# First attention: paired output products, scaled latent probabilities, one merged score tile

### Which function is being tuned?

```python
q = rope(h @ w_q); k = rope(h @ w_k); v = h @ w_v          # k, v: 8 heads, each for 4 heads of q
lk = rope((h @ w_lq) @ w_lk); lv = h @ w_lv                # 32 latent heads
attn = softmax(causal(q @ k.T * SCALE)) @ v
lat = softmax(causal(q @ lk.T * SCALE)) @ lv
x = x + ga * (attn @ w_o + lat @ w_lo)
```

### What was edited?

The output products of a head's two units are summed in PSUM, and one accumulation takes both, with the factor of the grouped unit. For that the latent probabilities are multiplied on ScalarE, row by row, by the ratio of the two totals, ahead of their transposes. The 128-column score tiles of both units are made by one product of 256 columns in the grouped unit's step, which needs the latent keys then; VectorE masks the latent half in the grouped step, once the first transposed part is out. The masking step multiplies by -SCALE and takes the minimum, so that the separate negation is gone and each exponential waits for its own tile. Queries, latent keys and their weights come a step earlier, output weights are loaded in the next step, and the first steps are laid out anew with a step more. The gates' rows are spread by one ScalarE instruction where four of VectorE did it. A call that kept TensorE busy in step 0 is gone.

```diff
 SCORE_BANK = [(1, 384), (2, 0), (1, 0), (0, 0)]
 SCORE_ORDER = (2, 0, 3, 1)
+UNIT_BANK = [(2, 256), (2, 0), (1, 0), (0, 0)]
+UNIT_ORDER = (2, 1, 0, 3)
...
-    LAG = 3
+    LAG = 4
     DIRECT = 4
-    FIRST_STEP = -2
-    STEPS = range(FIRST_STEP, U + LAG)
-    WS, QS = 4, 4
+    FIRST_STEP = -3
+    STEPS = range(FIRST_STEP, U + 3)
+    WS, QS, OS = 4, 3, 3
...
-        g, step = (0, s - FIRST_STEP) if s < UB else divmod(s, UB)
-        if step == 0:
+        g, step = divmod(s, UB) if s >= UB else (0, None)
+        if step == 0 or s == FIRST_STEP:
             found.append(("vT", g, 0))
-        if step == 1:
+        if step == 1 or s == FIRST_STEP + 1:
             found.append(("v", g, 0))
         if step in (1, 2):
             found += [("lv", g, 2 * (step - 1) + t) for t in range(2)]
+        elif step is None:
+            found += [("lv", 0, t) for t in {-1: (0, 1), 0: (2,), 1: (3,)}.get(s, ())]
+        if (s + 3) % K == 0 and (s + 3) // K < HEADS:
+            found.append(("q", (s + 3) // K, 0))
         if (s + 2) % K == 0 and (s + 2) // K < HEADS:
-            found.append(("q", (s + 2) // K, 0))
-        if (s + 2) % K and (s + 1) // K < HEADS:
-            found.append(("lk", (s + 1) // K, 0))
-        if s == FIRST_STEP or (s + 3) % UB == 0 and 0 < (s + 3) // UB < GROUPS:
+            found.append(("lk", (s + 2) // K, 0))
+        if (s + 3) % UB == 0 and (s + 3) // UB < GROUPS:
             found.append(("k", (s + 3) // UB, 0))
         return found
 
+    def products(s):
+
+        h, second = divmod(s - LAG, K)
+        if not 0 <= h < HEADS:
+            return []
+        if h == HEADS - 1:
+            return [] if second else [(h, t) for t in range(TB)]
+        return [(h, 2 * second + t) for t in range(2)]
+
 
     order = [("lq", 0, 0)]
     for s in STEPS:
-        order += [("wo", s - LAG, t) for t in range(TB) if 0 <= s - LAG < U] + items(s)
+        order += [("wo", h, t) for h, t in products(s)] + items(s)
...
         s = g * UB
-        piece_steps[s - 2].append(("lk", g, 0))
+        piece_steps[s - 3].append(("lk", g, 0))
     for h in range(1, HEADS):
-        piece_steps[max(K * h - 4, FIRST_STEP)].append(("q", h, 0))
+        piece_steps[max(K * h - 5, FIRST_STEP)].append(("q", h, 0))
     for u in range(U):
-        piece_steps[u].append(("wo", u, 0))
+        piece_steps[u + 1].append(("wo", u, 0))
...
-        kT, v, qT = sc.split("kT", [P, S]), sc.split("v", [P, TB, HD]), sc.split("qT", [P, 2, S])
-        lkT, lv = sc.split("lkT", [P, S]), sc.split("lv", [P, TB, GH * HD])
+        keysT, v, qT = sc.split("keysT", [P, K, S]), sc.split("v", [P, TB, HD]), sc.split("qT", [P, 2, S])
+        lv = sc.split("lv", [P, TB, GH * HD])
...
-        oT = sc.split("oT", [P, 2, S])
-        mx, neg = (sc.sb(n, [P, 2, TB]) for n in ("mx", "neg"))
-        total, inv = (sc.sb(n, [P, 4, TB]) for n in ("total", "inv"))
+        oT = sc.split("oT", [P, OS, S])
+        neg, total, inv, inv_latent, ratio = (sc.sb(n, [P, slots, TB]) for n, slots in (
+            ("neg", 2), ("total", 4), ("inv", 4), ("inv_latent", 2), ("ratio", 2)))
+        ratio_sum = sc.sb("ratio_sum", [P, 1])
...
-                act.wait_ge(neg_done, u + 1)
                 for i in tiles:
+                    act.wait_ge(masked, TB * u + (0, 2, 1, 3).index(i) + 1 if u % K else TB * u + UNIT_ORDER.index(i) + 1)
                     row = prob[:, u % 2, SCORE_AT[i]:SCORE_AT[i] + (i + 1) * P]
-                    act.activation(row, row, ACT.Exp, bias=neg[:, u % 2, i:i + 1], scale=SCALE,
+                    act.activation(row, row, ACT.Exp, bias=neg[:, u % 2, i:i + 1], scale=-1.0,
                                    accum_out=total[:, u % 4, i:i + 1]).then_inc(exp_done, 1)
...
-                if u >= 2:
-                    act.wait_ge(proj_done, use["wo", u - 2, TB - 1])
-                act.activation(oT.hi[:, u % 2, :], ps_o, ACT.Copy).then_inc(o_hi, 1)
+                if u >= OS:
+                    act.wait_ge(proj_done, use["wo", (u - OS) // K, TB - 1])
+                act.activation(oT.hi[:, u % OS, :], ps_o, ACT.Copy).then_inc(o_hi, 1)
+
+            def scale_latent(u):
+
+                if not exists(u) or u % K == 0:
+                    return
+                act.wait_ge(ratio_done, u // K + 1)
+                for i in range(TB):
+                    row = prob[:, u % 2, SCORE_AT[i]:SCORE_AT[i] + (i + 1) * P]
+                    act.activation(row, row, ACT.Copy, scale=ratio[:, u // K % 2, i:i + 1]).then_inc(scaled, 1)
...
                 turning = [item for item in items(s - 1) if is_rope(item)]
-                exponentials(s, SCORE_ORDER[:2])
+                exponentials(s, UNIT_ORDER[:2])
...
-                exponentials(s, SCORE_ORDER[2:])
+                exponentials(s, UNIT_ORDER[2:])
+                for item in items(s):
+                    if item[0] == "gate":
+                        spread_gate(item)
...
                 if alone:
                     swap(items(s)[0])
                 split_pieces(s)
-                for item in items(s):
+                first_v = [item for item in items(s)[:1] if item[0] == "v"]
+                for item in first_v:
+                    high(item)
+                scale_latent(s)
+                for item in items(s)[len(first_v):]:
                     if is_rope(item) and not alone:
                         swap(item)
                     elif item[0] in ("v", "lv"):
...
             def maxima(u, tiles):
                 for n in tiles if exists(u) else ():
-                    i = SCORE_ORDER[n]
-                    bank, at = SCORE_BANK[i]
-                    dve.wait_ge(scored, TB * u + max(n + 1, 2))
+                    second = u % K
+                    i = ((0, 2, 1, 3) if second else UNIT_ORDER)[n]
+                    bank, at = UNIT_BANK[i]
+                    at += P if second and i == 0 else 0
+                    dve.wait_ge(scored, scored_by(u) + (n if second else (1, 3, 3, 4)[n]))
                     dve.sem_inc(dve_waits, 1)
                     dve.tensor_tensor_reduce(prob[:, u % 2, SCORE_AT[i]:SCORE_AT[i] + (i + 1) * P],
                                              ps_s[:, bank, at:at + (i + 1) * P], k["mask"][:, S - (i + 1) * P:S],
-                                             1.0, LOWEST, ALU.add, ALU.max, mx[:, u % 2, i:i + 1]).then_inc(masked, 1)
-
-            def negative(u):
-                if exists(u):
-                    dve.wait_ge(masked, TB * (u + 1))
-                    dve.tensor_scalar(neg[:, u % 2], mx[:, u % 2], -SCALE, None, ALU.mult).then_inc(neg_done, 1)
+                                             -SCALE, -LOWEST, ALU.add, ALU.min, neg[:, u % 2, i:i + 1]).then_inc(masked, 1)
 
             def inverse(u):
                 if exists(u):
                     dve.wait_ge(exp_done, TB * (u + 1))
-                    dve.reciprocal(inv[:, u % 4], total[:, u % 4]).then_inc(inv_done, 1)
+                    h = u // K
+                    if u % K == 0:
+                        dve.reciprocal(inv[:, h % 4], total[:, u % 4]).then_inc(inv_done, 1)
+                    else:
+                        dve.reciprocal(inv_latent[:, h % 2], total[:, u % 4]).then_inc(latent_inv, 1)
+                        dve.wait_ge(latent_inv, h + 1)
+                        wait(dve, scaled, TB * (h - 1))
+                        dve.tensor_tensor_reduce(ratio[:, h % 2], total[:, (u - 1) % 4], inv_latent[:, h % 2], 1.0, 0.0,
+                                                 ALU.mult, ALU.add, ratio_sum[:]).then_inc(ratio_done, 1)
...
+            def accumulate(h, t):
+
+                item = ("wo", h, t)
+                total_to = acc if h * K < U - DIRECT else x
+                dve.wait_ge(inv_done, h + 1)
+                dve.wait_ge(proj_done, use[item])
+                dve.wait_ge(bank_free, use[item] - 1)
...
@@ -740,29 +786,32 @@
             for s in STEPS:
                 before = items(s - 1)
                 short = bool(before) and before[-1][0] == "lk"
-                maxima(s, () if short else (0, 1))
+                first = s % K
+                maxima(s, () if short else range(first, 2))
                 if before:
                     out_of_psum(before[-1])
-                maxima(s, (0, 1, 2, 3) if short else (2, 3))
-                negative(s)
-                if s - LAG == U - 1:
-                    next_norm.rows_vector(dve, last_unit)
+                maxima(s, range(first if short else 2, 4))
+                if s == STEPS[-1]:
+                    next_norm.rows_vector(dve, last_head)
                     break
-                accumulate(s - LAG, 0)
-                accumulate(s - LAG, 1)
+                found = products(s)
+                for h, t in found[:1]:
+                    accumulate(h, t)
                 if s >= U:
                     o_low(s - 2)
                 pT_low(s - 1, 0)
-                accumulate(s - LAG, 2)
-                accumulate(s - LAG, 3)
```

(138 more changed lines are left out.)

5 lines of the change are left out of this document (2 added, 3 removed).

### Where does the old version spend its time?

How to read it: one execution, slowest core, us unless ns; L and a number is a source line. 1 busy time by engine, 2 the same in 40 slices (tenths; PEclk the granted TensorE clock), 3 DMA queues, 4 the chain that set the end, 5 groups by cost and what they waited for, 6 DMA issues and landing times. The chain is left out here.

```text
span 1109.8 us, 17579 instructions; the slowest of 8 cores (1102.6 to 1109.8 us)
## 1 busy us (share of the span) xinstructions
PE 1040.1 (94%) x5453; PEld 874.9 (79%) x5453; DVE 788.5 (71%) x1806; ACT 668.2 (60%) x1538; POOL 654.3 (59%) x511
## 2 busy tenths in 40 slices
PE   3989999999989999999998999999989987999987
PEld 2778888888878888888887888888757776888765
DVE  5358877887887788788788678768875354555557
ACT  4557755765665576567566557656557236667454
POOL 3656945764674576467467546736539427687353
PEclk9999999999999999999999999999999889999989
DMA  8212322142132214114121211311124035565561
GB/s 249 66 29 58 106 58 76 50 122 67 40 106 58 76 48 123 61 47 124 42 81 51 76 29 40 86 39 49 39 74 123 10 94 143 145 175 146 146 204 44
DMA packets 76673, 94.22 MB, mean 85 GB/s; under 512 B 5699, under 2 KB 40387, under 8 KB 76582
## 3 DMA queue, kind: packets, MB, share of 16 engines
q1 hardware_dynamic: 76582, 93.10, 29.5%
HBM read 92.56 MB, written 0.26 MB: 84 GB/s over the span
## 5 line engine op out<-in xcount | busy, mean ns | idle before, releaser
L551 ACT ACTIVATE a_prob<-a_prob,a_neg 128x384 f32<-128x384 f32 (+3 forms) x256 | 141.4, 555 | 173.3 <-DVE a_neg L680 173.3
L481 POOL TENSOR_TENSOR a_rope<-a_rope,a_sin 128x512 f32<-128x512 f32 x72 | 92.9, 1290 | 211.5 <-ACT a_rope L532 211.5
L715 DVE SCALAR_TENSOR_TENSOR all_acc<-a_ps_x,a_inv,all_acc 128x512 f32<-128x512 f32 x236 | 176.3, 747 | 21.5 <-PE a_ps_x L64 3.6
L673 DVE CUSTOM_DVE_ANT_0 a_prob<-wide_ps_wide,a_mask 128x384 f32<-128x384 f32 (+3 forms) x256 | 112.6, 484 | 46.0 <-PE wide_ps_wide L64 45.9
L62 PE MATMUL a_ps_x<-a_wo_lo,a_oT_hi 128*128 128x512 f32 x256 | 112.4, 439 | 13.1 <-DVE a_rope L623 8.9
L697 DVE TENSOR_TENSOR a_pT_lo<-a_ps_t,a_pT_hi 128x384 fp32r<-128x384 f32 (+1 forms) x192 | 108.9, 595 | 11.2 <-ACT a_pT_hi L560 5.6
L484 POOL TENSOR_TENSOR a_rope<-a_rope 128x512 f32<-128x512 f32 x72 | 94.4, 1311 | 13.6 <-DVE a_rope L623 2.9
L64 PE MATMUL a_ps_x<-a_wo_hi,a_oT_hi 128*128 128x512 f32 x256 | 100.4, 392 | 0.0
L63 PE MATMUL a_ps_x<-a_wo_hi,a_oT_lo 128*128 128x512 f32 x256 | 100.4, 392 | 0.0
L469 POOL TENSOR_TENSOR a_wo_lo<-wide_ring,a_wo_hi 128x512 fp32r<-128x512 f32 x65 | 84.7, 1303 | 24.2 <-ACT a_wo_hi L524 24.2
L843 PE MATMUL a_ps_t<-all_ident,a_prob 128*128 128x128 f32 x640 | 91.1, 273 | 3.4 <-DVE a_pT_lo L697 3.4
(11 more groups left out here) (365 smaller groups left out, 3272.6 us busy)
## 6 DMA issues: line engine op xcount, KB each, us to landing
wide_ring<-in_L_attn_w_q SPq DMA_DIRECT2D x64, 256.0 KB, 3.6
wide_ring<-in_L_attn_w_o SPq DMA_DIRECT2D x64, 256.0 KB, 2.9
all_x<-in_L_wmod SPq DMA_DIRECT2D x11, 1024.0 KB, 5.8
wide_ring<-in_L_attn_w_lv SPq DMA_DIRECT2D x32, 256.0 KB, 3.1
wide_ring<-in_L_attn_w_lo SPq DMA_DIRECT2D x32, 256.0 KB, 2.7
wide_ring<-in_L_ffn_w SPq DMA_DIRECT2D x24, 256.0 KB, 2.8
wide_ring<-in_L_attn_w_k SPq DMA_DIRECT2D x16, 256.0 KB, 3.0
wide_ring<-in_L_attn_w_v SPq DMA_DIRECT2D x16, 256.0 KB, 3.2
```

The lines of the kernel that those rows point to most:

```text
L481: pool.tensor_tensor(swapped[:, n % 2], swapped[:, n % 2], k["sin"][:], ALU.mult).then_inc(sin_done, 1)
L551: act.activation(row, row, ACT.Exp, bias=neg[:, u % 2, i:i + 1], scale=SCALE, accum_out=total[:, u % 4, i:i + 1]).then_inc(exp_done, 1)
L673: dve.tensor_tensor_reduce(prob[:, u % 2, SCORE_AT[i]:SCORE_AT[i] + (i + 1) * P], ps_s[:, bank, at:at + (i + 1) * P], k["mask"][:, S - (i ...
L715: dve.scalar_tensor_tensor(total_to[:, t, :], bank_of(item), inv[:, u % 4, t:t + 1], total_to[:, t, :], ALU.mult, ALU.add).then_inc(bank_f ...
```

### How fast was the old version?

| what | value |
|---|---|
| time, median of 3 runs | 1112.08 us (1112.07 to 1114.9) |
| the profiled execution's own time, and its span | 1112.02 us, 1109.8 us |
| busy share of the span: PE, DVE, ACT, POOL | 94%, 71%, 60%, 59% |
| 0 to 45 us: PE busy, granted clock | 45.00 us, 0.89 |
| 60 to 100 us: PE, DVE, ACT busy | 36.57, 27.57, 27.43 us |
| 100 to 400 us: PE, DVE, ACT busy | 295.49, 241.25, 190.32 us |
| 455 to 700 us: PE, DVE, ACT busy | 240.72, 194.16, 153.61 us |
| 700 to 760 us: PE, DVE, ACT busy | 59.92, 43.80, 36.63 us |
| 760 to 860 us: PE, DVE, ACT busy | 90.18, 76.24, 63.05 us |
| accumulation of output products on DVE | 236 of 128x512, 747 ns each |
| exponentials on ACT | 256, 555 ns each, four shapes |

### What was predicted before the run?

TensorE's program order was taken to set the first attention's time. Score tiles -10, rope waits -4, late scaling +5, start and end +4 sum to -5 us: 1107 us expected, between 1096 and 1120.

### Did it help?

The kernel now needs 4.9% more time.

The changed kernel takes 1166.88 us against 1113.36 us, both medians; the ratio is 1.0488, with a 95% interval of 1.0471 to 1.0505. It is slower by 54 us.

The account below looks back on a forecast made before the run.

Parts of the forecast that it names:

- The paired products do not shorten TensorE, they relieve VectorE: First attention's output products: still 24 passes of 512 columns a head; VectorE loses four 0.75 us accumulations a head and negated maxima.
- The narrow score tiles save 10 us of TensorE: First attention's scores: two 128-column tiles (0.66 us) become one of 256 (0.36), 0.30 us a head, 32 heads, about 10 us less.
- TensorE's waits for the rope product fall by half: First attention: TensorE's 8.9 us of waits for VectorE's rope product, in seven places, halve as VectorE is relieved, 4 us less.
- The scaling costs 1.8 us a head on ScalarE, and some 5 us of the time: Before the latent transposes: four scalings take 1.8 us; steps with three or four weight splits come 0.5 to 1 us late.
- The start and the end of the stage cost 4 us: First attention: scaling and paired products lie open at its end, first scores await a third rotated operand; about 4 us more.
- The way to the other side: Strongest contrary case: scaling late by 0.8 us at nearly every head, 25 us instead of 5, 1125 us; slower overall given 0.29.

### Why was the prediction wrong?

The prediction was 1107 us, 5 us faster, between 1096 and 1120; the kernel takes 1166.88 us. The main cause is the scaling of the latent probabilities in ScalarE's program order: put into the kernel before by itself it costs 58 us (1171.95 us), and the changed kernel without it comes down to 1126.67 us at the lowest, 39 us back. With the scaling kept but moved to VectorE it takes 1143.47 us at the lowest, so that 22 of these 39 us hang on the place in ScalarE's order. With the scaling out and GpSimd's weights moved ahead of its rotations the changed kernel is nearly level with the one before (median 1123.10 us, lowest 1110.86, ratio 1.0050 with an interval of 1.0002 to 1.0098).

- **The paired products do not shorten TensorE, they relieve VectorE.** Right. VectorE is busy 674.0 us instead of 788.5, and TensorE has as many passes of output products as before. The kernel without scaling and with GpSimd's weights ahead, which has that relief too, is no faster than the kernel before.

- **The narrow score tiles save 10 us of TensorE.** Right as to TensorE's work. The scores of a head's two units took 2 x 1.93 us before; in the changed kernel those of a latent unit, for one, take 1.58 us, from 406.39 to the transposes at 407.97 us (core 0's timeline):

```profile
406.39 0.34 PE L64 MATMUL wide_ps_wide<-a_keysT_lo,a_qT_hi 128*128 128x384 f32 x1
...
406.92 0.28 PE L64 MATMUL wide_ps_wide<-a_keysT_lo,a_qT_hi 128*128 128x256 f32 x1
...
407.28 0.40 PE L64 MATMUL wide_ps_wide<-a_keysT_lo,a_qT_hi 128*128 128x512 f32 x1
...
407.97 0.60 PE L904 MATMUL a_ps_t<-all_ident,a_prob 128*128 128x128 f32 x4
```

  The grouped unit's take 1.95 us, so a head saves 0.33 us where 0.30 was forecast. (The 0.33 us charged to one narrow tile was in part the next tile's: by the starts of their passes before, 128 columns took 0.29 us and the 512 behind them 0.76, not 0.72.) Take from a group of eight units TensorE's standing time (gaps between its matmuls' starts beyond what their columns take) and its matmuls at half the clock, and 92.2 us of its work are left, against 93.5 before. But the saving does not reach the end: where operands arrive late, shorter work only means longer waiting.

- **TensorE's waits for the rope product fall by half.** Wrong. From 135 to 700 us they rose from 8.9 us to 11.9. In the program the product waits for ScalarE's swaps; VectorE stood 77.6 us of the span ahead of it until a swap was done, against 29.3 before, so for the most part it was not room that it lacked.

- **The scaling costs 1.8 us a head on ScalarE, and some 5 us of the time.** The work was right (1.92 us), the price was the step that failed: by the runs it is 39 us (left out of the changed kernel) to 58 us (put alone into the kernel before). The prediction weighed the scaling against one consumer, the transposes in TensorE's next step, and found that it just fits or comes 0.5 to 1 us late. Even for these the price was too low: the waits that end with a scaling are 11.3 us in six of the eight groups of four heads. What it left out is what stands behind the scaling in ScalarE's order: the swaps for the rotation of queries and keys. GpSimd waits for these, and in the sixth step of each group it holds a weight behind them which TensorE needs; the next exponentials come after them too. With the scaling alone put into the kernel before, GpSimd's waits for the swaps on core 0, from 135 to 700 us, grew from the first row to the second:

```profile
POOL a_rope L481 <- ACT a_rope L532: 162.6, 38, 9.7
POOL a_rope L482 <- ACT a_rope L533: 190.8, 34, 9.7
```

  (They are 225.6 us in the changed kernel and 214.7 without its scaling; most of that rise is the new layout's.) That the way through GpSimd costs time is shown by one exchange: with the scaling kept and the weights ahead of the rotations the changed kernel took 1133.92 us at the lowest, 32 us back. The work of the scaling so goes into the time more than whole: 1.55 us of multiplications a head in the old order made each head 2.0 us longer, a part of it in matmuls at half the clock behind the waits. That ScalarE was busy only 60% of the span was no reserve, as its idle time lies where it waits for VectorE and TensorE, 173.3 us of it ahead of the exponentials before:

```profile
L551 ACT ACTIVATE a_prob<-a_prob,a_neg 128x384 f32<-128x384 f32 (+3 forms) x256 | 141.4, 555 | 173.3 <-DVE a_neg L680 173.3
```

- **The start and the end of the stage cost 4 us.** Too low: up to unit 8 (of 64, two a head) the change loses 5.4 us, and from unit 56 on 6.3 us. Without scaling and with the weights ahead, unit 8 comes 1.3 us earlier than before, so the start's loss goes with the scaling and GpSimd's order.

- **The way to the other side**, a scaling late by 0.8 us at nearly every head, 25 us. The direction came true, at twice the size, but not in this way: from 135 to 700 us TensorE waited for a scaling only seven times, 9.5 us in all and 2.1 us at the most. The larger part of the loss stands in other waits, behind what follows the scaling.

A rest is not the scaling's. Without it the changed kernel still loses some 15 us by the lowest times, without it and with GpSimd's weights ahead it has 25.3 us of standing time in six groups against 14.0 before, and this eats what the narrower scores save. TensorE's waits there from 135 to 700 us name it: gates spread by ScalarE behind the exponentials (7.8 us), the values' low part (5.4 us) and the rope product (7.1 us). No run took these away one by one, so their price is not shown.

### What carries over to other kernels?

Before work is put on an engine that looks idle, read its program order in that step: what stands behind the new work, which engine waits for that, and what this one holds in its own order behind the wait. The price is the lateness of all these, not the busy share and not the first consumer. And when a tuned schedule turns late everywhere at once, with many small waits and no large one, look for a chain through two engines' orders: here one exchange of order on GpSimd, with no work removed, returned about 30 us of 54 by the lowest times.

### What did the runs show of the hardware?

VectorE's multiplication of two operands in SBUF, with its sum, mostly takes 0.68 us; beside GpSimd's instructions it took up to 1.84 us. VectorE and GpSimd on core 0 of the changed kernel, in the fifth step of a group:

```profile
407.57 1.84 DVE L697 CUSTOM_DVE_ANT_0 a_misc<-all_x,a_silu_c 128x512 f32<-128x512 f32 x1
...
409.56 1.53 DVE L697 CUSTOM_DVE_ANT_0 a_misc<-all_x,a_silu_c 128x512 f32<-128x512 f32 x1
...
411.02 0.68 DVE L666 TENSOR_TENSOR a_rope<-a_ps_x,a_cos 128x512 f32<-128x512 f32 x1
```

```profile
407.56 1.29 POOL L490 TENSOR_TENSOR a_wk_lo<-wide_ring,a_wk_hi 128x512 fp32r<-128x512 f32 x1
408.81 1.74 POOL L502 TENSOR_TENSOR a_rope<-a_rope,a_sin 128x512 f32<-128x512 f32 x1
```

The times fit two engines that take turns: the first of VectorE's ends 0.6 us after GpSimd's first, GpSimd's second is 0.45 us longer than its usual 1.29, and VectorE's second ends 0.5 us after that. After 130 us, 17 of 40 such instructions took over 1.2 us, each beside one of GpSimd's, against 5 of 40 before, since the new layout puts them beside GpSimd's work. The Trainium skill says of this, in SBUF — State Buffer, "Who interferes with whom", that a VectorE instruction with two SBUF inputs contends with a GpSimd instruction that reads SBUF, and that the ports which the two share are an exclusive lock. The trace agrees. The rope product stands behind these multiplications in VectorE's order, and in the step after TensorE stood 8.1 us in six groups ahead of the output products; without scaling, where 14 of 40 are as long, 4.3 us. How much of it the contention costs was not tested by itself.

The second is the granted clock on two cores of one die. Core 6 of the changed kernel, five stretches of 30 us (us, PE busy, PEld, DVE, ACT, POOL, granted clock, DMA share, GB/s):

```profile
90.00:120.00 30.00, 29.71 (x145) 25.85 (x145) 16.81 (x47) 23.38 (x55) 17.02 (x14) 0.82 0.13 36
120.00:150.00 30.00, 28.78 (x139) 24.75 (x138) 15.91 (x43) 20.54 (x50) 23.20 (x19) 0.81 0.45 112
150.00:180.00 30.00, 29.70 (x139) 25.53 (x138) 16.20 (x43) 16.97 (x40) 12.59 (x10) 0.81 0.14 39
180.00:210.00 30.00, 29.76 (x141) 25.59 (x140) 17.62 (x44) 18.26 (x42) 14.26 (x11) 0.81 0.28 78
210.00:240.00 30.00, 29.46 (x142) 25.78 (x143) 19.35 (x48) 20.41 (x49) 21.16 (x17) 0.81 0.24 55
```

Core 7 shows the same, cores 4 and 5 of the same die had 0.94 to 1.00. It lies between the levels of 1.2 and 2.4 GHz. Before it, from 60 to 90 us, core 6 was granted 1.00; from 240 to 270 us it had 0.93 again. Core 6 came to unit 24 at 350.5 us and core 0 at 344.9: a fifth of the clock, over 150 us, cost 6 us. From 90 to 240 us passes of 512 columns start 0.263 us apart on core 6 against 0.229 on core 0, and TensorE's standing time is 3.6 us against 16.9, so the slower matmuls mostly filled the time in which it would have waited.
